# Prefix softmaxes ahead of the experts' last sum, layer statistics one tile at a time, and a gate multiplied into output weights

## The edit

It has four parts. On VectorE both prefix softmaxes that can be made early, softmax(0) and softmax(1), now come in step 71 of the experts; the sum of the last expert group and the statistics of tile 3 follow softmax(2). Since that last sum still reads its PSUM bank, the units of the windowed attention take their two output banks in the other order. The gate ga is multiplied into one copy of the output weights per batch on GpSimd, in steps 57 to 60, and the residual is then a single addition out of PSUM. In the local layers the statistics of the first two feed-forward groups, two lots of four tiles, are made one tile per unit in units 20 to 27; their roots, and the first group's normalization in two halves, move to earlier units as well. Two small moves go with it: a ScalarE square and a transpose of TensorE at the seam between the attentions.

```diff
-            add(NG8 - 1)
             settle, ahead, rest = last.vector(dve, steps)
-            main(settle, ahead)
+            main(settle, ahead, lambda: add(NG8 - 1))
             rest()
...
-    wo = ssb("d_wo", [P, D])
+    wo = ssb("d_wo", [P, B, D])
...
-    yg = ssb("yg", [P, 2, D])
...
-        for dst, src in ((wqkv[:, :], A["d_wqkvT"]), (wo[:, :], A["d_woutT"]), (hmask[:, :], A["c_hmask"]),
+        for dst, src in ((wqkv[:, :], A["d_wqkvT"]), (wo[:, 0, :], A["d_woutT"]), (hmask[:, :], A["c_hmask"]),
...
+        def gate_output(b):
+            pool.wait_ge(w_loaded.sem, 80)
+            part = pool.tensor_tensor(wo[:, b, :], wo[:, 0, :], c.rowB[:, c.L1GA, b, :], ALU.mult)
+            if b:
+                chain(part)
+            else:
+                part.then_inc(kx_wo_set.sem, 1)
 
         def early(s):
+            if s in (57, 58, 59, 60):
+                gate_output(60 - s)
             if at(s, 0) is not None:
                 first_root(at(s, 0))
...
             if s == 69:
-                pool.wait_ge(kx_zeroed.sem, 1)
+                pool.wait_ge(kx_wo_set.sem, 1)
                 keys(0)
             if s == 70:
                 rstd(2)
...
         def resid(w):
-            t, b = tile(w)
             dve.wait_ge(y_ready.sem, w + 1)
-            chain(dve.tensor_tensor(yg[:, w % 2, :], PS[:, UBANK + w % 2, Y0:Y0 + D], c.rowB[:, c.L1GA, b, :], ALU.mult))
-            dve.tensor_tensor(xt(w), xt(w), yg[:, w % 2, :], ALU.add).then_inc(c.resid_done.sem, 1)
+            y = PS[:, UBANK + (w + 1) % 2, Y0:Y0 + D]
+            dve.tensor_tensor(xt(w), xt(w), y, ALU.add).then_inc(c.resid_done.sem, 1)
...
@@ -1450,17 +1457,20 @@
             if s == 69:
                 stats(2)
             if s == 71:
+                softmax(0)
                 apply(2)
-                softmax(0)
-
-        def main(settle, ahead):
-            dve.wait_ge(added.sem, added.at(2 * B))
+                softmax(1)
+
+        def main(settle, ahead, add_last):
             for u in range(U):
                 for s in range(STEPS):
-                    if u or s:
+                    if u or s > 1:
                         softmax(STEPS * u + s)
-                    if s == 0:
-                        if u and u + 2 < U:
+                    if u == 0 and s == 2:
+                        add_last()
+                        stats(3)
+                    if s == 0 and u:
+                        if u + 2 < U:
                             apply(u + 2)
                         if u + 3 < U:
                             stats(u + 3)
...
-            ub = UBANK + u % 2
+            ub = UBANK + (u + 1) % 2
             pe.wait_ge(pT_ready.sem, k + 1)
             if k == 0:
+                pe.wait_ge(pre_done.sem, 2 * B)
+            if s == 0 and u == 1:
                 pe.wait_ge(added.sem, added.at(2 * B))
-            if s == 0 and u == 1:
-                pe.wait_ge(pre_done.sem, 2 * B)
...
         def project(w):
             pe.wait_ge(oT_ready.sem, w + 1)
-            pe.matmul(PS[:, UBANK + w % 2, Y0:Y0 + D], oT[:, w % 2, :], wo[:, :], start=True, stop=True).then_inc(y_ready.sem, 1)
+            if w == 0:
+                pe.wait_ge(kx_wo_set.sem, 2)
+            pe.matmul(PS[:, UBANK + (w + 1) % 2, Y0:Y0 + D], oT[:, w % 2, :], wo[:, w % B, :], start=True, stop=True).then_inc(y_ready.sem, 1)
...
                 for u in range(nunits):
-                    if u in (nunits - 8, nunits - 7):
-                        own_half(L, u - nunits + 8)
-                    if u == nunits - 3:
+                    if u in (nunits - 15, nunits - 14):
+                        own_half(L, u - nunits + 15)
+                    if u == nunits - 6:
                         rstd(L, 0)
+                    if u == nunits - 2:
+                        rstd(L, 1)
                     attend(L, u)
-                rstd(L, 1)
...
-            if u == nunits - 3:
-                apply(L, 0)
+            if u in (nunits - 4, nunits - 3):
+                apply_to(L, 0, range(2 * (u - nunits + 4), 2 * (u - nunits + 5)))
...
+        def stats_of(L, g, b):
+            if b == 0:
+                dve.wait_ge(zh_copied.sem, zh_copied.at(f(L, g)))
+                dve.wait_ge(zg_loaded[g % 2].sem, zg_loaded[g % 2].at(16 * 2 * (G // 2 * L + g // 2 + 1)))
+            steps(dve.bn_stats(c.stat6[:, g % 2, b, :], zg[:, g % 2, b, :]))
+            last = dve.bn_aggr(c.meanvar[:, g % 2, b, :], c.stat6[:, g % 2, b, :])
+            if b == B - 1:
+                last.then_inc(fstat_ready.sem, 1)
...
-        def apply(L, g):
-            dve.wait_ge(frstd_ready.sem, frstd_ready.at(f(L, g)))
-            if f(L, g) > 2:
-                dve.wait_ge(fxT_psum.sem, fxT_psum.at(f(L, g) - 2))
-            for b in range(B):
+        def apply_to(L, g, part):
+            if 0 in part:
+                dve.wait_ge(frstd_ready.sem, frstd_ready.at(f(L, g)))
+                if f(L, g) > 2:
+                    dve.wait_ge(fxT_psum.sem, fxT_psum.at(f(L, g) - 2))
+            for b in part:
                 last = dve.tensor_scalar(c.xn[:, g % 2, b, :], zg[:, g % 2, b, :], c.meanvar[:, g % 2, b, 0:1],
                                          c.rstd[:, g % 2, b:b + 1], ALU.subtract, ALU.mult)
-            last.then_inc(fxn_ready.sem, 1)
+            if B - 1 in part:
+                last.then_inc(fxn_ready.sem, 1)
+
+        def apply(L, g):
+            apply_to(L, g, range(B))
...
             for L in range(DEPTH):
                 for u in range(nunits):
                     attend(L, u)
-                    if u == nunits - 4:
-                        stats(L, 0)
-                    if u == nunits - 3:
-                        stats(L, 1)
+                    if nunits - 12 <= u < nunits - 4:
+                        stats_of(L, (u - nunits + 12) // B, u % B)
                 attend(L, nunits)
                 apply(L, 1)
                 dve.wait_ge(w_loaded.sem, w_loaded.at(16 * 5 * (L + 1)))
...
-            if k in (AHEAD + 2, AHEAD + 3, AHEAD + 5):
+            if k in (AHEAD + 1, AHEAD + 3, AHEAD + 5):
                 squares(0, (k - AHEAD - 1) // 2)
...
             elif v == B:
-                pe.wait_ge(done.resid.sem, done.resid.at(NT - 1))
+                pe.wait_ge(done.resid.sem, done.resid.at(NT))
...
             project_v(0, 0)
-            turn_z(0, B)
             project_v(0, 1)
             hide(0, 0)
+            turn_z(0, B)
```

More of the change, by code:

```diff
@@ L205, in front @@
     mx, rs = ssb("mx", [P, 2, G4 * H0]), ssb("rs", [P, 2, G4 * H0])
-    rk, cx, cxT, wctx = ssb("rk", [P, 1]), late_y[:, 0, :], late_y[:, 1, :], late_o[:, 0, :]
+    rk, cx, cxT, wctx = ssb("rk", [P, 1]), late_y[:, 1, :], late_y[:, 2, :], late_o[:, 0, :]
     NL = NC + 4
@@ L1237, in windowed_attention @@
     w_loaded = signal("d_loaded")
-    pre_psum, pre_done, kx_zeroed, v_filled = signal("pre_psum"), signal("pre_done"), signal("kx_zeroed"), signal("v_filled")
+    pre_psum, pre_done, kx_wo_set, v_filled = signal("pre_psum"), signal("pre_done"), signal("kx_wo_set"), signal("v_filled")
     hrep_ready = signal("hrep_ready")
@@ L1321, in zero @@
         def zero():
-            pool.memset(kx[:, :, :, 2 * W1:3 * W1], 0.0).then_inc(kx_zeroed.sem, 1)
+            pool.memset(kx[:, :, :, 2 * W1:3 * W1], 0.0).then_inc(kx_wo_set.sem, 1)
+        def gate_output(b):
[5 more added lines that the diff above has]
+                part.then_inc(kx_wo_set.sem, 1)
         def early(s):
+            if s in (57, 58, 59, 60):
+                gate_output(60 - s)
             if at(s, 0) is not None:
@@ L1364, in divide @@
         def divide(w):
-            o = PS[:, UBANK + w % 2, 0:H1 * VW1].rearrange("p (h e) -> p h e", e=VW1)
+            o = PS[:, UBANK + (w + 1) % 2, 0:H1 * VW1].rearrange("p (h e) -> p h e", e=VW1)
             dve.wait_ge(u_psum.sem, w + 1)
@@ L1511, in take_o @@
             act.wait_ge(oT_psum.sem, w + 1)
-            act.activation(oT[:, w % 2, :], PS[:, UBANK + w % 2, OT0:OT0 + P], ACT.Copy).then_inc(oT_ready.sem, 1)
+            act.activation(oT[:, w % 2, :], PS[:, UBANK + (w + 1) % 2, OT0:OT0 + P], ACT.Copy).then_inc(oT_ready.sem, 1)
         def take_p(k):
@@ L1669, in weigh_pre @@
                 pe.wait_ge(pre_done.sem, 2 * u + 2)
-            last = pe.matmul(PS[:, UBANK + u % 2, (g % 2) * n:(g % 2 + 1) * n], pb[:, g % 2, :],
+            last = pe.matmul(PS[:, UBANK + (u + 1) % 2, (g % 2) * n:(g % 2 + 1) * n], pb[:, g % 2, :],
                              vpre[:, b, g % 2, :, :].rearrange("p h e -> p (h e)"), start=False, stop=True,
@@ L1677, in turn_o @@
             pe.wait_ge(o_ready.sem, w + 1)
-            pe.transpose(PS[:, UBANK + w % 2, OT0:OT0 + P], on[:, w % 2, :, :].rearrange("p h e -> p (h e)"),
+            pe.transpose(PS[:, UBANK + (w + 1) % 2, OT0:OT0 + P], on[:, w % 2, :, :].rearrange("p h e -> p (h e)"),
                          ident[:, :]).then_inc(oT_psum.sem, 1)
@@ L1761, in windowed_attention @@
```

(2 more changed lines are left out.)

## What the kernel has to compute

```python
# four batches, 16 heads of 8: window of 64 and a global prefix of 16 keys
h = _layernorm(x, axis=-1) * (1 + ca) + sa
x = x + ga * _L1_attn_ref(h, L1_attn_w_qkv, L1_attn_w_out)   # softmax(scores) @ v, then o @ w_out.T
h = _layernorm(x, axis=-1) * (1 + cb) + sb
x = x + gb * _L1_ffn_ref(h, ...)                             # two layers, DEPTH = 2:

def _layer(x, wqkv, qs, ksc, wo, lg, lb, w1, b1, w2, b2):    # 8 heads of 64
    h = shift_token(x)
    q, k, v = jnp.split(h @ wqkv, 3, axis=-1)
    ...                                                      # l2norm, scales, rotary_xpos
    x = x + local_attention(q, k, v) @ wo
    h = shift_token(x)
    mu = h.mean(-1, keepdims=True)
    var = h.var(-1, keepdims=True)
    h = (h - mu) / jnp.sqrt(var + 1e-05) * lg + lb
    a, g = jnp.split(h @ w1 + b1, 2, axis=-1)
    return x + (a * jax.nn.gelu(g, approximate=False)) @ w2 + b2
```

## Where the time went without the edit

| what | value |
|---|---|
| time, median of 3 (lowest to highest) | 1361.44 us (1357.42 to 1361.47) |
| the profiled execution: time, span | 1357.41 us, 1355.6 us |
| busy share: TensorE, its weight loads, VectorE, ScalarE, GpSimd | 93%, 73%, 78%, 64%, 53% |
| chain that ended last: TensorE, VectorE, ScalarE, GpSimd | 71%, 16%, 6%, 3% |
| 285 to 290 us: TensorE busy, granted clock | 2.85 of 5 us, 1.00 |
| 290 to 295 us, then each 5 us to 310, then 310 to 315 us: granted clock | 0.56, then 0.50, then 0.89 |
| 610, 620, 630 and 640 us, 10 us each (hand-over to the local layers): granted clock | 0.92, 0.74, 0.83, 0.66 |
| 860 to 880 us (units of the first local layer): TensorE, VectorE, GpSimd busy of 20 us | 20.00, 18.35, 15.33 |
| 880 to 900, 900 to 920 us (end of those units): TensorE busy of 20 us, clock | 17.98 and 16.46, 1.00 |
| 1260 to 1280 us (the same in the second layer): TensorE busy of 20 us, clock | 16.45, 0.91 |

### One profiled run, no edit

One profiled execution on the slowest core, in us unless ns is written; L12 is line 12 of the kernel. 1 busy time (PEld: TensorE's weight loads), 2 busy tenths in 40 slices (PEclk: granted clock), 3 DMA queues, 4 the chain that ended last, 5 costly groups with the idle time before them and its releaser, 6 DMA issues.

```text
span 1355.6 us, 39915 instructions
## 1 busy us (share of the span) xinstructions
PE 1262.8 (93%) x16229; PEld 987.2 (73%) x16229; DVE 1057.3 (78%) x2379; ACT 866.9 (64%) x2061; POOL 720.6 (53%) x591
## 2 busy tenths in 40 slices
PE   5869999989999999997999999989979999999897
PEld 5758888867677777775688888866557888887665
DVE  5958656647887887877899999976769999998586
ACT  5642232245666666664899999964459999998532
POOL 5512254532445534436887777853347777788110
PEclk9979999979999999998999999999999999999999
DMA  5032552202000000000000000010010000000011
GB/s 165 32 78 51 125 126 65 63 2 71 11 3 3 3 3 3 3 6 26 10 9 10 17 10 10 2 31 21 19 27 10 10 12 15 10 6 2 7 32 49
DMA packets 51675, 39.32 MB, mean 29 GB/s; under 512 B 30867, under 2 KB 41510, under 8 KB 51366
## 3 DMA queue, kind: packets, MB, share of 16 engines
q1 hardware_dynamic: 51056, 36.57, 10.6%
q10 hardware_dynamic: 438, 0.20, 0.1%
HBM read 28.10 MB, written 2.37 MB: 22 GB/s over the span
## 4 chain that ended last, share of the span: by engine, by line
PE 71%; DVE 16%; ACT 6%; POOL 3%; issue 3%; ACTq 0%; DVEq 0%; POOLq 0%
PE PS L2586 6%; PE PS L2506 5%; PE PS L1618 5%; PE PS L2479 4%; PE PS L2490 4%; PE PS L2526 4%; PE PS L2451 4%; PE PS L2417 4%; PE PS L1627 4%; PE PS L2595 3%; PE PS L2418 3%; PE PS L2419 3%; PE PS L590 3%; PE PS L1659 2%; DVE d_mx L1388 2%
## 5 line engine op out<-in xcount | busy, mean ns | idle before, releaser
L1964 POOL TENSOR_TENSOR turn<-qk,sinl 128x1024 f32<-128x1024 f32 x64 | 215.7, 3370 | 105.8 <-DVE qk L2102 105.8
L1957 POOL TENSOR_TENSOR rn<-ss,neghalf 128x16 f32<-128x16 f32 x64 | 209.3, 3270 | 33.1 <-DVE ss L2095 32.6
L2301 ACT ACTIVATE kx<-PS,e_mx 128x128 f32<-128x128 f32 x512 | 151.2, 371 | 18.7 <-DVE e_mx L2086 18.7
L1388 DVE TENSOR_REDUCE d_mx<-PS 128x4 f32<-128x576 f32 x128 | 96.6, 755 | 60.3 <-PE PS L1618 58.0
L788 ACT ACTIVATE m_work<-PS 128x512 f32<-128x512 f32 x72 | 43.0, 597 | 122.1 <-PE PS L570 122.1
L1516 ACT ACTIVATE pa<-PS 128x512 f32<-128x512 f32 x128 | 76.4, 597 | 62.9 <-PE PS L1627 62.7
L1059 DVE TENSOR_TENSOR m_work<-m_work,PS 128x512 f32<-128x512 f32 x72 | 49.3, 686 | 68.9 <-ACT m_work L788 67.9
L1618 PEld LDWEIGHTS PS<-kx,d_q 32*64 32x64 f32 x2048 | 67.0, 135 | 49.2 <-issue 33.7
L2086 DVE TENSOR_REDUCE e_mx<-PS 128x8 f32<-128x1024 f32 x64 | 78.2, 1222 | 29.6 <-PE PS L2479 29.6
L1618 PE MATMUL PS<-kx,d_q 32*64 32x256 f32 (+1 forms) x2048 | 99.1, 309 | 0.0
L1526 ACT ACTIVATE pm<-pm 128x512 f32<-128x512 f32 x128 | 80.6, 630 | 27.4 <-DVE pp L1393 26.7
(11 more groups left out here) (274 smaller groups left out, 3588.7 us busy)
## 6 DMA issues: line engine op xcount, KB each, us to landing
cb<-comb_rows SPq DMA_DIRECT2D x16, 512.0 KB, 8.8
Z<-comb_rows SPq DMA_DIRECT2D x16, 512.0 KB, 9.4
zs<-Z SPq DMA_DIRECT2D x64, 32.0 KB
out_x<-X SPq DMA_DIRECT2D x8, 256.0 KB, 2.4
zs<-Z SPq DMA_DIRECT2D x64, 31.8 KB
pa<-Z SPq DMA_DIRECT2D x16, 127.0 KB
X<-in_L_attn_x SPq DMA_DIRECT2D x3, 512.0 KB, 7.5
turn<-in_e_wqkv SPq DMA_DIRECT2D x2, 768.0 KB, 4.2
```

What stands on the lines that cost most here:

```text
L1388: chain(dve.tensor_reduce(mx[:, par, :, :], s, AX.X, ALU.max))
L1957: pool.tensor_tensor(rn[:, v % 2, :], ss[:, v % 2, :], c.neghalf[:, :], ALU.pow).then_inc(rn_ready.sem, 1)
L1964: pool.tensor_tensor(rot[:, :, :, :], x, bc(sinl[:, t, :, :], 2, H2), ALU.mult).then_inc(rot_ready.sem, 1)
L2301: last = act.activation(pm[:, v % 2, h, r, j, :], PS[:, SBANK + r, at * KEYS2:(at + 1) * KEYS2], ACT.Exp, bias=mx[:, v % 2, r, at:at + 1])
```

## On the chip

Change in run time: -1.5%.

The changed kernel takes 1338.78 us (median of 4 executions, 1336.63 to 1340.76) against 1359.43 us for the kernel before beside it (1355.14 to 1361.47): a ratio of 0.9845, 95% interval 0.9818 to 0.9872, or 20.7 us less. 1349 us was forecast, with 1340 as the lower end of the range.

A forecast was written before the change was run, and what follows sets the result against it. Three short stretches around TensorE pauses were taken to bound the kernel where the change acts. Gains of 2.1 + 6 + 4 + 0.5, about 12 us, led from 1361.4 to 1349 us, range 1340 to 1359.

The forecast's parts named there:

- The pause and its time: Start of the windowed attention: with both softmaxes first, TensorE's 2.15 us pause nearly closes and the transposes come 2.1 us earlier.
- The clock: Behind that pause, granted clock 0.50 from 290 to 310 us costs 8 us; full clock at three in four, 6 us.
- The ends of the local layers: Ends of both local layers' units: statistics spread one tile to a unit win about 2 us each, 4 us in all.
- The allowance for other waits: Ends of both local layers: each is partly bound by other waits, so about 2 us is won at each.
- The hand-over: Hand-over to the last stage: only there does the residual's multiplication (0.28 us) sit in the chain, worth 0.5 us.
- The gate elsewhere: The 32 residual multiplications lie mostly under TensorE's work; GpSimd's four products of weights run while it has room.
- The strongest way to the other side: Clock still falls at the start or another pause, and spread statistics lengthen eight units per layer: about 1363 us; slower 0.06.

## Afterwards

### Why the prediction was right in direction and too small

**The main cause.** The kernel became 20.7 us faster, and the largest part, about half, is that a pause of TensorE of 2.15 us at the start of the windowed attention was closed to 0.48 us. That won 10.3 us between the same two instructions, the experts' last product and the 21st softmax maximum of the windowed attention (63.7 against 53.4 us). With the pause left where it was and filled with 18 transposes whose results are not used, the stretch took 55.8 us at a granted clock of 1.00; so 7.9 us of the 10.3 were the clock, which in the kernel before stood at 1.2 GHz (0.50) for 20 us behind the pause, and 2.4 us were the earlier softmax. The second part is the statistics of the feed-forward groups, made one tile at a time instead of four: 7.5 us at the ends of the two local layers' units, and with them alone put back the kernel took 1345.86 us against 1338.49. The third is the hand-over from the windowed attention to the local layers, 4.1 us. The other stretches gave 3.8 us back in these traces.

The forecast had about 12 us in four terms: 2.1 us for the pause, 6 for the clock behind it, 4 for the two ends, 0.5 for the hand-over.

**The pause and its time, right.** The prediction put the transposes behind the pause 2.1 us earlier. They came 1.7 us earlier behind the experts' last product, and filling the pause showed 2.4 us for the order over the whole stretch.

**The clock, right in mechanism, mis-sized.** It was estimated at 8 us where it fell, and counted at 6, three chances in four. The measured 7.9 us confirms the 8 for the execution that it was estimated from. What failed was the belief in one price. With the pause put back into the changed kernel, the clock was down for 7 us and the stretch took 4.7 us more; in the first trace of the kernel before, it was down for 20 us; in a second trace of the same kernel, for about 75 us, and the stretch took 85.2 us. Behind the same 2.15 us the time at the lower level differs from one execution to the next. The kernel before took from 1349 to 1387 us in later executions, the changed one 1336.6 to 1340.8 in all eight. The forecast took a quantity that varies for a constant, and 20.7 us is itself what one series gave: against the later series the change is worth 28 to 40 us by the medians (1366.54 and 1378.60 less 1338.49), and fastest against fastest, 1348.59 less 1336.63, it is worth 12 us. What sets the length of the low stretch stays open.

The Trainium skill, in "TensorE: Matmul & The Clock Gate", section "What's actually happening", says that "the default state is throttled, and activity releases the throttle". The filled pause agrees, with 1.00 instead of 0.50 behind it; the long execution, down beside a TensorE busy 5.00 of every 5 us, shows that the release can be late.

**The ends of the local layers, right in mechanism, mis-sized.** They were put at 2 us each because other waits would end next. The end of a layer's units took 54.0 and 55.7 us before and 51.1 after, in both layers and in both traces of the changed kernel: 2.9 and 4.6 us. With the statistics alone put back it was 55.1 and 55.7. Two things were wrong in the term. The allowance for other waits was too large: in the first layer the time from one maximum to the next fell from 10.5 to 8.3 us where the second lot of statistics (1.2 us) and the wait of 0.92 us for a root behind GpSimd's long power had stood, and from 8.6 to 7.8 us where the first lot had stood, 3.0 us together at full clock. And the prediction priced no clock here. The kernel before has a pause of TensorE of 2.12 us at these ends as well. Behind it the clock fell in some executions and not in others; where it fell, as in the second layer of the first trace, the end took 55.1 to 55.7 us instead of 54.0, so some 1.6 us of the 4.6 are clock. With the statistics spread there is no such pause, and the clock stood at 1.00 in all ten ends traced. The spread cost the units nothing: in the first layer the eight units that carry the statistics took 67.7 us before and after.

**The hand-over, the step that failed.** It was put at 0.5 us, for a product of 0.28 us taken out of the chain. It won 4.1 us (30.4 against 26.3). The prediction did not price the one-line move of a square: VectorE idled 2.56 us for it, a row that was in the trace, and with the square alone put back the hand-over took 2.7 us more. And it read the gate by its product. What left the chain was also the addition behind it. With both operands in SBUF it took 2.46 us at this place, beside a GpSimd product that ended just before it, and 0.29 us in most others. In the changed kernel, with one operand in PSUM, it took 0.28 us; but it also began 0.26 us ahead of that GpSimd product, so the place alone does not show which of the two spared it. Some of that wait only moved: a small maximum of two SBUF tensors, 0.18 us before, now takes 1.21 us in its place. With the gate alone back in the residual the hand-over took 1.5 us more, so that square and gate together account for the 4.1 us.

The Trainium skill, in "GPSIMD Engine Reference", section "1. Specifications", has GpSimd's SBUF interfaces shared with VectorE, with contention for VectorE instructions with two SBUF inputs. The trace agrees: the same addition of two SBUF operands took 2.46 us beside the GpSimd product and 0.29 us with none beside it.

**The gate elsewhere, right in part.** The 32 products of 0.28 us were expected to lie under TensorE's work, and the windowed units took the same time with and without them. That GpSimd's products of weights were free was wrong: the last 21 steps of the experts took 54.7 us in every trace with them and 54.0 us in every trace without, 0.7 us, because a normalization on VectorE came later and took 1.28 us beside GpSimd instead of 0.35. With the gate back in the residual and without these products the whole kernel took 1337.68 us, against 1338.49, with ranges that overlap. This part of the change gained nothing that the times show.

**The strongest way to the other side** did not come. The clock did fall at the hand-over, to 0.84 and 0.71 in one trace of the changed kernel and to 0.54 and 0.66 in the other, but it had done so before too (0.74 and 0.66). It also fell in one trace of the changed kernel behind the first layer's groups (0.93), which cost 1.7 us once and not in its second trace.

### What to carry to other kernels

Look for a pause of TensorE with a low granted clock behind it, and read the price between the same two instructions in more than one execution; if executions of one kernel spread by per cents, look there first. Closing such a pause can be worth more than its own length, and work of no use put into it shows the clock's share without moving anything. At a seam, add up every wait on the chain, also for a one-line move, and ask of each elementwise instruction whether all its operands lie in SBUF while GpSimd works.

### What the runs showed of the hardware

- The same 2.15 us of idle TensorE was followed by a granted clock of 0.50 for about 7, 20 and 75 us in three executions. In the last, TensorE was busy 5.00 us of every 5 from 290 to 365 us, and the clock rose only then.
- At the ends of the local layers' units 2.12 us of idle TensorE was followed by a lower clock (0.50, for some 3 us) in five of eight cases, and by none in three.
- 18 transposes of 128x128, 2.19 us together, in the pause of 2.15 us kept the clock at 1.00 in the one trace taken. Their results were not used.
- A VectorE addition of 128x128 took 0.28 us with one operand in PSUM, each of 32 times (277 to 288 ns), once of them wholly beside a GpSimd product of 128x128. With both in SBUF it took 0.29 us in most places, but 1.13 us where it began 0.06 us behind a GpSimd product of 128x512, and 2.46 us where it began 0.05 us behind one of 128x1024; each time it ended just behind the GpSimd product.
- A VectorE normalization of 128x128 out of SBUF took 0.35 us, and 1.28 us where it began 0.08 us behind a GpSimd product of 128x512.
